# Stage 2 of a four-layer kernel: another order on TensorE, z in halves, and nine counts on another engine

**Profiler page.** One profiled execution on the slowest core, in us unless ns is written; L12 is line 12 of the kernel. 1 busy time (PEld: TensorE's weight loads), 2 busy tenths in 40 slices (PEclk: granted clock), 3 DMA queues, 4 the chain that ended last, 5 costly groups with the idle time before them and its releaser, 6 DMA issues.

```text
span 3370.2 us, 38781 instructions
## 1 busy us (share of the span) xinstructions
PE 2406.1 (71%) x12378; PEld 1991.6 (59%) x12378; DVE 2313.4 (69%) x4028; ACT 1792.3 (53%) x3425; POOL 848.4 (25%) x2430
## 2 busy tenths in 40 slices
PE   3244545442600867999999997669999649999998
PEld 2133434332400755878787886557888547888887
DVE  7878898987599733767677766657777745445443
ACT  2659898998298113555555553145666424333332
POOL 1035555554055000322222221122232220000000
PEclk7677777766855867999999997579999879999999
DMA  4000000000000056444444441032222044233232
GB/s 175 16 1 0 1 0 1 0 0 0 14 0 0 19 225 205 140 123 140 132 131 134 138 116 34 13 87 58 57 57 60 23 172 157 94 101 112 94 107 72
DMA packets 93983, 253.77 MB, mean 75 GB/s; under 512 B 17692, under 2 KB 18972, under 8 KB 86628
## 3 DMA queue, kind: packets, MB, share of 16 engines
q1 hardware_dynamic: 91236, 243.00, 23.2%
q0 software_dynamic: 2560, 8.42, 0.7%
HBM read 162.20 MB, written 22.05 MB: 55 GB/s over the span
## 4 chain that ended last, share of the span: by engine, by line
PE 56%; DVE 24%; ACT 11%; issue 3%; POOL 3%; DMA 2%; SPq 1%; POOLq 0%; ACTq 0%; DVEq 0%; PEldq 0%
PE ps L92 14%; PE ps L94 13%; PE ps L93 13%; ACT b_junk L814 5%; DVE b_junk L1273 4%; PE ps L2170 3%; DVE c_junks L1431 3%; PE ps L2026 2%; PE ps L2005 2%; PE ps L2330 2%; ACT c_junks L163 1%; DVE g_pT_lo L1743 1%; PE ps L2160 1%; PE ps L2161 1%; DVE ln_stats L1113 1%
## 5 line engine op out<-in xcount | busy, mean ns | idle before, releaser
L814 ACT ACTIVATE b_junk<-b_z,b_tk 128x2048 int8<-128x2048 f32 x260 | 516.6, 1993 | 28.7 <-POOLq L574 25.2
L1273 DVE TENSOR_SCALAR_CACHE_REDUCE b_junk<-b_z,b_tk 128x2048 int8<-128x2048 f32 x156 | 360.5, 2342 | 42.4 <-POOL b_tk L590 41.7
L639 POOL TENSOR_SCALAR e_p<-e_p,e_st 128x512 f32<-128x512 f32 x256 | 172.7, 693 | 658.1 <-DVE e_st L1527 658.1
L917 ACT ACTIVATE e_p<-ps,e_st 128x512 f32<-128x512 f32 x256 | 173.6, 685 | 144.8 <-DVE e_st L1516 144.8
L2026 PE MATMUL ps<-b_tout,xT_hi 128*128 128x512 f32 x256 | 128.4, 502 | 139.1 <-DVE xT_lo L1289 139.1
L673 POOL TENSOR_SCALAR g_p<-g_p,g_st 128x128 f32<-128x128 f32 (+3 forms) x256 | 131.4, 532 | 315.4 <-DVE g_st L1724 315.4
L1522 DVE TENSOR_TENSOR e_pT_lo<-ps,e_pT_hi 128x512 fp32r<-128x512 f32 x256 | 173.8, 679 | 46.4 <-ACT e_pT_hi L923 42.7
L588 POOL TENSOR_SCALAR b_tk<-b_tk 128x1 f32<-128x1 f32 x364 | 121.2, 333 | 222.2 <-ACT b_junk L814 179.4
L1031 ACT ACTIVATE g_p<-ps,g_st 128x128 f32<-128x128 f32 (+3 forms) x256 | 131.5, 526 | 80.6 <-DVE g_st L1719 80.6
L1080 ACT ACTIVATE h_sg<-ps 128x512 f32<-128x512 f32 (+1 forms) x80 | 44.1, 551 | 243.4 <-PE ps L94 243.3
L1835 DVE TENSOR_TENSOR h_h<-ps,h_sg 128x512 f32<-128x512 f32 (+1 forms) x80 | 50.9, 636 | 171.7 <-ACT h_sg L1080 171.6
(11 more groups left out here) (469 smaller groups left out, 8349.3 us busy)
## 6 DMA issues: line engine op xcount, KB each, us to landing
h_w<-in_l_blob SPq DMA_DIRECT2D x80, 512.0 KB, 3.6
e_g<-e_g_kept SPq DMA_DIRECT2D x32, 1024.0 KB, 6.2
e_qkw<-e_qkw_kept SPq DMA_DIRECT2D x32, 640.0 KB, 4.3
h_w<-in_l_blob SPq DMA_DIRECT2D x80, 256.0 KB, 2.7
e_xs<-e_q_hi SPq DMA_DIRECT2D x128, 128.0 KB, 2.3
e_g_kept<-e_g SPq DMA_DIRECT2D x8, 1024.0 KB, 6.0
e_xs<-e_k_hi SPq DMA_DIRECT2D x64, 128.0 KB, 2.3
e_k<-e_k_hi SPq DMA_DIRECT2D x64, 128.0 KB, 2.3
```

What stands on the lines that cost most here:

```text
L814: act.activation(b_junk[:, g, :], b_z[:, i % 2, g, :], ACT.Sign, bias=cand[:, g:g + 1], scale=-1.0 if g == 1 else 1.0, accum_out=cnt[:, g: ...
L917: act.activation(e_p[:, h % 2, t, :], ps[:, (h * TB + t) % 3, :], ACT.Exp, bias=e_st[:, h % 2, t:t + 1], accum_out=e_st[:, h % 2, 4 + t:5 ...
L1273: dve.tensor_scalar(b_junk[:, g, :], b_z[:, i % 2, g, :], cand[:, g:g + 1], 0.0, ALU.is_ge, ALU.add, accum_out=cnt[:, g:g + 1])\
```

**Starting point.**

- median of 3 runs: 3373.0 us
- the profiled execution, its time: 3371.9 us
- its span: 3370.2 us
- instructions: 38781
- TensorE, VectorE, ScalarE, GpSimd busy: 71, 69, 53, 25% of the span

**Reference program.**

```python
xn = (x - mean(x)) / sqrt(var(x) + 1e-5)          # per row of 512
z = xn @ ternary(W_syn).T + b_syn                 # 2048 rows, 2048 hidden values each
thresh = top_k(z, 204)[0][:, -1:]                 # per row
hidden = where(z >= thresh, relu(z), 0)
out = hidden @ ternary(W_out).T + b_out
y = layernorm(xn + out) * gamma + beta
x = x + tanh(g_ffn[0]) * y
```

**Modification.**

- TensorE's order: the transposes of the hidden rows of pair 0 stand ahead of the pairs. In a pair it is then: product of p, transposes of the hidden rows of p + 1, transposes of a tile, half of z.
- z is made in halves: quarters 0 and 1 in pair B_LOW[t], quarters 2 and 3 in the next. VectorE moves each half one pair later.
- The pairs of the steps are new: the normalization and the transposes of tile t in pair 2, 4, 6, 8, its parts and the first half of z in 3, 5, 7, 9, the maxima in 10, 11, 12, 12.
- VectorE counts group 1 in the odd rounds too in pairs 1, 3, 5, 12 of batch 0 and 0, 9, 10, 11, 12 of batch 3. ScalarE leaves these nine counts out, and GpSimd uses the constant for VectorE's count there.

```diff
@@ -21,7 +21,12 @@
 HID = 2048
 HC = HID // P
 B_PIECES = 4
-B_XN, B_LOW, B_MADE, B_Z, B_TOP = (2, 4, 7, 8), (4, 6, 8, 9), (4, 7, 8, 9), (6, 8, 9, 10), (7, 10, 11, 11)
+B_XN, B_LOW, B_TOP = (2, 4, 6, 8), (3, 5, 7, 9), (10, 11, 12, 12)
+B_EVEN = {0: (1, 3, 5, 12), B - 1: (0, 9, 10, 11, 12)}
+
+
+def b_shared(i, r):
+    return r % 2 and r // 2 not in B_EVEN.get(i, ())
 
 
 def b_bank(n):
@@ -581,7 +586,7 @@
                     for g in (2, 0, 3, 1):
                         q = slice(g, g + 1)
                         pool.wait_ge(sem(f"search_cnt{g}"), ROUNDS * i + r + 1)
-                        if g == 1 and r % 2:
+                        if g == 1 and b_shared(i, r):
                             k(pool.tensor_scalar(take[:, q], cnt[:, q], float(HID - 2 * SYN_K), now[:, q], ALU.is_le, ALU.mult))
                         else:
                             enough = float(SYN_K if g < 2 else 2 * SYN_K - HID)
@@ -837,7 +842,8 @@
                                     b_turned_scalar(i + 1, t)
                         b_count_scalar(i, 2 * p + 1, 2)
                         b_count_scalar(i, 2 * p + 1, 3)
-                        b_count_scalar(i, 2 * p + 1, 1)
+                        if b_shared(i, 2 * p + 1):
+                            b_count_scalar(i, 2 * p + 1, 1)
                 for j in range(TB):
                     for q in range(4):
                         b_hidden_scalar(B - 1, j, q)
@@ -1248,8 +1254,8 @@
                     dve.tensor_tensor(xT_lo[:, :, q], ps[:, 3, :].rearrange("p (c t) -> p c t", c=C), xT_hi[:, :, q].bitcast(F32), ALU.subtract)\
                         .then_inc(sem("ln_xT"), 1)
 
-                def b_z_vector(i, t):
-                    for q in range(4):
+                def b_z_vector(i, t, quarters):
+                    for q in quarters:
                         dve.wait_ge(sem("b_z_ps"), (i * TB + t) * 4 + q + 1)
                         dve.scalar_tensor_tensor(b_z[:, i % 2, t, q * BANK:(q + 1) * BANK], ps[:, 4 + q, :], b_st[:, 2:3],
                                                  b_bsyn[:, q * BANK:(q + 1) * BANK], ALU.mult, ALU.add).then_inc(sem("b_z_used"), 1)
@@ -1316,9 +1322,9 @@
                 for t in range(TB):
                     b_turned_vector(0, t)
                     if t:
-                        b_z_vector(0, t - 1)
+                        b_z_vector(0, t - 1, range(4))
                         b_top_vector(0, t - 1)
-                b_z_vector(0, TB - 1)
+                b_z_vector(0, TB - 1, range(4))
                 b_top_vector(0, TB - 1)
                 b_begin_vector(0)
                 for i in range(B):
@@ -1326,6 +1332,8 @@
                         b_count_vector(i, 2 * p, 0)
                         b_count_vector(i, 2 * p, 1)
                         b_count_vector(i, 2 * p + 1, 0)
+                        if not b_shared(i, 2 * p + 1):
+                            b_count_vector(i, 2 * p + 1, 1)
                         if i:
                             if p in (2, 4, 6, 8):
                                 b_sum_vector(i - 1, (p - 2) // 2)
@@ -1345,8 +1353,9 @@
                                 if p == B_LOW[t]:
                                     b_turned_vector(i + 1, t)
                             for t in range(TB):
-                                if p == B_Z[t]:
-                                    b_z_vector(i + 1, t)
+                                for v in range(2):
+                                    if p == B_LOW[t] + 1 + v:
+                                        b_z_vector(i + 1, t, range(2 * v, 2 * v + 2))
                                 if p == B_TOP[t]:
                                     b_top_vector(i + 1, t)
                     b_end_vector(i)
@@ -1993,10 +2002,10 @@
                         u = pe.transpose(ps[:, 3, c * P:(c + 1) * P], xn[:, t % 2, c * P:(c + 1) * P], ident[:, :])
                     u.then_inc(sem("ln_xT_ps"), 1)
 
-                def b_z_tensor(i, t):
+                def b_z_tensor(i, t, quarters):
                     x = slice(t % 2 * P, (t % 2 + 1) * P)
                     pe.wait_ge(sem("ln_xT"), TB * xT_turn("b", i) + t + 1)
-                    for q in range(4):
+                    for q in quarters:
                         n = (i * TB + t) * 4 + q
                         if n >= 4:
                             pe.wait_ge(sem("b_z_used"), n - 3)
@@ -2031,23 +2040,25 @@
                 for t in range(TB):
                     if t + 1 < TB:
                         b_turn_tensor(0, t + 1)
-                    b_z_tensor(0, t)
+                    b_z_tensor(0, t, range(4))
                 for i in range(B):
+                    if i:
+                        for q in range(2):
+                            b_hidden_tensor(i - 1, 0, q)
                     for p in range(ROUNDS // 2):
                         if i and p < 2 * TB:
                             for q in range(2):
-                                b_hidden_tensor(i - 1, p // 2, p % 2 * 2 + q)
+                                b_out_tensor(i - 1, p // 2, p % 2 * 2 + q)
+                        if i and p + 1 < 2 * TB:
+                            for q in range(2):
+                                b_hidden_tensor(i - 1, (p + 1) // 2, (p + 1) % 2 * 2 + q)
                         if i + 1 < B:
                             for t in range(TB):
-                                if p == B_LOW[t]:
+                                if p == B_XN[t]:
                                     b_turn_tensor(i + 1, t)
-                        if i and p < 2 * TB:
-                            for q in range(2):
-                                b_out_tensor(i - 1, p // 2, p % 2 * 2 + q)
-                        if i + 1 < B:
-                            for t in range(TB):
-                                if p == B_MADE[t]:
-                                    b_z_tensor(i + 1, t)
+                                for v in range(2):
+                                    if p == B_LOW[t] + v:
+                                        b_z_tensor(i + 1, t, range(2 * v, 2 * v + 2))
                 for q in range(2):
                     b_hidden_tensor(B - 1, 0, q)
                 for n in range(4 * TB):
```

**Outcome.** Change in run time: -0.82%.

The changed kernel takes 3345.75 us (median of 4 runs, 3344.26 to 3349.02) against 3374.23 for the kernel before, measured beside it: a ratio of 0.9918 with a 95% interval of 0.9900 to 0.9935. The forecast was 3340 with a range of 3333 to 3356. It gained 28.5 us where 32.8 were forecast.

What follows compares the result with a forecast made beforehand. Stage 2 was taken as bound by ScalarE in batch 0 and by waits for TensorE's transposes in batches 1 and 2. Gains 13.0 + 13.4 + 6.8 - 0.4 = 32.8 us took 3373.0 to 3340, range 3333 to 3356.

Steps and rivals of the forecast that it cites:

- What bounds the kernel: Stage 2 search: ScalarE bounds batch 0; in batches 1 and 2 fifteen microseconds belong to nobody's work, mostly waits for TensorE.
- the forecast's own signs for these batches: Batches 1 and 2: 153 to 155 us, VectorE over 97% busy, no ScalarE wait for TensorE over 2 us.
- Part 1, VectorE's walk: Batches 1 and 2: VectorE's work summed pair by pair sets the length; gains 13.0 and 13.4 us.
- the step "TensorE's order": Batch 1: transposes behind the product and z in halves behind them remove waits of 7.85 and 5.8 us.
- The step on TensorE's chain: Batches 1 and 2: hidden rows reach ScalarE with 1 us waits in pairs 5 and 7; half a z fits before products.
- The end of a batch: Batch 1, pair 12: two maxima fall into VectorE's 2.89 us idle time; batch ends at 498.8 instead of 511.69.
- Part 2: Batch 0: four of group 1's counts move from ScalarE to VectorE; gain 6.8 us.
- Part 3: Batch 3: moved counts lose 2.3 us through pair 0 and gain 1.8 in pairs 9 to 12; net 0.4 lost.
- Rival A: Stage 2: engines bound pair by pair, batches 1 and 2 at 156 us; 3352; chance 0.23 including values towards the forecast.
- Rival B: Stage 2: VectorE is all that counts, batches 1 and 2 shrink to 151.7 us; gain 40, time 3333; chance 0.09.
- Rival C: Stage 2: TensorE goes cold from shorter bursts, batches 1 and 2 5 us longer; 3385; chance 0.06 with weaker forms.

Runs made afterwards that it cites:

- the transposes first: Changed kernel with TensorE doing the next tile's transposes ahead of the half of z, not behind it: 3339.62 us, ratio 0.9899.

**Why the prediction was right, and where it missed.**

**What bounds the kernel: right.** Fifteen microseconds of each of batches 1 and 2 belonged to nobody; with the order that the forecast assumed, 13.3 and 13.7 of them went. In the changed kernel itself it was 9.5 and 10.1, and the forecast's own signs for these batches did not come: 157.2 and 157.1 us instead of 153 to 155, VectorE at 96.4 and 96.5% instead of over 97, waits of ScalarE for TensorE of up to 3.5 us instead of 2, and another order on TensorE.

**Part 1, VectorE's walk: right in its terms, wrong in the order on TensorE.** Pair 4 was forecast at 11.87 us from start to start and took 11.84, pair 5 14.40 and 14.35, pairs 10 and 11 10.34 each, and they took 10.3. Pairs 6 to 9 took 12.31, 13.65, 12.13 and 11.59 where 11.87, 12.14, 10.67 and 10.94 were forecast: 4.1 us more. With the transposes first they took 11.85, 12.09, 10.63 and 11.17. The longer ones follow ScalarE's two waits for a tile's transposes, which the step "TensorE's order" left out, since it read the half of z as standing behind the transposes. The step on TensorE's chain asked what stands ahead of the hidden rows and ahead of the product, and did not ask the same of the third thing that comes from TensorE. With that order mended the measured batches are the forecast ones within half a microsecond.

**The end of a batch: right.** Two maxima in the idle time, no wait behind them.

**Part 2: right.** Batch 0 was forecast at 132.7 and took 133.2.

**Part 3: right in kind; the size of the net loss stays open.** A net loss of 0.4 us was forecast and 0.1 seen against the one trace of before; over all kernels the five counts cost 1.1, though with TensorE's order of before they gained 1.2. ScalarE's wait in pair 1 was forecast at 6 us and is 5.53. The four late counts gain 1.6, forecast 1.8. The count in pair 0 costs 2.7 to 3.1, forecast 2.3; with the share that goes with the products taken off, by the estimate above, it costs what was forecast.

**Rival A** (engines bound pair by pair, 156 us for batches 1 and 2) came within 1.2 us of the measured batches, by accident: its mechanism is not what lengthened them. VectorE did wait for tries, 4.1 us in batch 1, but in pairs 2, 3 and 6 to 9 and not in 4 and 5. With nothing but TensorE's order mended, the batches fell to 153.3 and 153.5, and these waits to 0.7 us. In batch 0 it would have left nothing, and 6.3 us were gained. **Rival B** (VectorE is all) is nearly true of batches 1 and 2 once the order is mended: 151.1 busy of 153.3. **Rival C**, TensorE going cold in batches 1 and 2, did not happen: six of the eight halves of batch 1 ran at 4.0 us for 16 matmuls or less, each behind other work, and the granted clock was 0.76 after 0.77. The last two, 32 matmuls together, came after 14.27 us of idle time and took 9.50; a whole z late in batch 1 before took 9.2. By the Trainium skill's rule on short groups (TensorE: Matmul & The Clock Gate, section on HAM oscillation), each group that is shorter than the wait before it starts cold; the six halves did not. What the section says of the wait alone, that the next group starts cold behind it, is what the products of even pairs in batch 3 show, before the change and after it: idle for 5.4 to 10.9 us, then matmuls 0.43 us apart, though from pair 2 on the work between two of these waits, some 13 us, is longer than they are. Filling the idle time there was worth 4.9 us. In batches 1 and 2 such products start at the lower clock as well (5.7 to 6.0 us in batch 1 of the changed kernel); there VectorE was the later engine, and no run filled those.

**The times.** The median moved by 28.5 us, the spans of the two profiled executions by 27.7, the searches by 25.7. The remaining 2 to 3 us lie in stages where nothing changed and that scatter by 13 us between kernels.

**What to carry to other kernels.**

On an engine that works through a fixed list, ask of every step that another engine waits for what stands ahead of it in the list, and read that off the loops as they are written: two steps in one loop over t are interleaved by t, not one kind after the other. A block need not be cut in pieces to get out of the way; a place where nothing is due for its length does the same (153.1 us against 153.3 for halves in the right order). Work moved to an engine with idle time gained, 4.25 us in batch 0 and 1.6 in batch 3; one count more ahead of the step that the next chain starts from cost 3.1.

**What the runs showed of the hardware.**

- In batches 1 to 3 of all these kernels a product of 16 matmuls took 5.3 to 6.8 us wherever TensorE had been idle for over 4 us, and 3.9 or 4.0 where it had worked up to 1 us before. With that goes that batch 3 varied from 145.9 to 147.7 us with the same work in it: the four products of even pairs took 23.0 us together in the shortest and 25.9 in the longest.
- Useless matmuls pay if they reach up to the product: idle times of 3.9 us ahead of it left it at the lower clock, and so did 2.1 and 2.4, while after 1.2 us and less it ran at the higher one. Of the odd pairs' products there, one after 2.8 us and one of four after 3.1 us still ran at the higher clock, and one after 2.5 us began at the higher and fell to the lower after six matmuls, so these are single cases and no threshold.
- A step of GpSimd on one column, usually 0.29 us, can take 1.94 us while VectorE works on two operands in SBUF. Beside a count of VectorE alone, which reads one, none of 794 steps of the search in the kernel before was over 0.32 us. There, in order of time, this one runs from 389.35 to 391.29, beside the mask of 388.77 to 391.11:

```profile
389.35 1.94 POOL L588 TENSOR_SCALAR b_tk<-b_tk 128x1 f32<-128x1 f32 x1 [1.31 <-ACT b_junk L814]
```
